# Second feed-forward: two groups of gate and up products made token tile by token tile

### Which function is being tuned?

```python
def _L0_ffn_ref(x, gate_w, up_w, down_w, gate_s, up_s, down_s):
    ...
    g = jnp.einsum('th,ih->ti', xf, gate_w) * gate_s      # HIDDEN 256, INTER 704
    u = jnp.einsum('th,ih->ti', xf, up_w) * up_s
    hdn = jax.nn.silu(g) * u
    out = jnp.einsum('ti,hi->th', hdn, down_w) * down_s
...
x = x + _L0_attn_b_ref(_layernorm(x, axis=-1), ...)
x = x + _L0_ffn_ref(_layernorm(x, axis=-1), ...)
```

### Which lines change?

On VectorE, tile 0 is normalised before tile 1 is added, and tile 0's low part is made before tile 1 is normalised. On TensorE, groups 0 and 1 are made for tile 0 (128 columns) and then for tile 1, in the order shown, each with waits for its own tile's inputs; groups 2 to 5 stay whole. The filler transposes go from 14 to 6 and from 5 to 2.

```diff
-        def gate_up(t, low):
+        def gate_up(t, low, columns=slice(0, QN)):
...
-                        mm = nc.tensor.matmul(dst[t % 2], wt[:, kk, w], xt[:, kk, :],
+                        mm = nc.tensor.matmul(dst[t % 2][:, columns], wt[:, kk, w], xt[:, kk, columns],
                                               start=(not low and n == 0 and kk == 0), stop=(low and kk == KD - 1))
...
-        keep_busy(L, self.y[0], 14)
+        keep_busy(L, self.y[0], 6)
 
         pe.wait_ge(self.attention_added, NOWN)
+        def by_tile(n, t):
+            pe.wait_ge(self.xt_hi_done, n + 1)
+            gate_up(t, False, self.tokens(n))
+            pe.wait_ge(self.xt_lo_done, n + 1)
+            return gate_up(t, True, self.tokens(n))
+
         turn_in(0)
-        keep_busy(L, self.y[0], 5)
+        keep_busy(L, self.y[0], 2)
+        by_tile(0, 0)
         turn_in(1)
+        by_tile(0, 1)
         for t in range(FT + 1):
-            if t == 0:
-                pe.wait_ge(self.xt_hi_done, NOWN)
-            elif t >= 2:
+            if t < 2:
+                by_tile(1, t).then_inc(self.gu_done, 1)
+            else:
 
                 pe.wait_ge(self.hid_done, t - 1)
-            gate_up(t, False)
-            if t == 0:
-                pe.wait_ge(self.xt_lo_done, NOWN)
-            gate_up(t, True).then_inc(self.gu_done, 1)
+                gate_up(t, False)
+                gate_up(t, True).then_inc(self.gu_done, 1)
...
             for n, t in enumerate(OWN):
+                if n == 1:
+                    normalise(L, dve, norm, OWN[0:1], 0, 3)
                 dve.wait_ge(y_done, n + 1)
                 nc.vector.tensor_tensor(L.tile(t), L.tile(t), y_b[n][:, 0:D], ALU.add).then_inc(x_added, 1)
                 dve.wait_ge(x_added, n + 1)
                 statistics(L, dve, norm, [t], n, HALF + n + 1)
-            normalise(L, dve, norm, OWN[0:1], 0, 3)
+            own_ffn.input_lo(dve, 0)
             normalise(L, dve, norm, OWN[1:], 1, 4)
-            own_ffn.input_lo(dve, 0)
             own_ffn.input_lo(dve, 1)
```

### Where does the old version spend its time?

How to read it: one execution, slowest core, us unless ns; L and a number is a source line. 1 busy time by engine, 2 the same in 40 slices (tenths; PEclk the granted TensorE clock), 3 DMA queues, 4 the chain that set the end, 5 groups by cost and what they waited for, 6 DMA issues and landing times.

```text
span 222.3 us, 4776 instructions; the slowest of 8 cores (219.7 to 222.3 us)
## 1 busy us (share of the span) xinstructions
PE 206.4 (93%) x1731; PEld 178.7 (80%) x1731; DVE 149.1 (67%) x395; ACT 129.5 (58%) x270; POOL 96.9 (44%) x154
## 2 busy tenths in 40 slices
PE   6699999898999999999999988999999998989994
PEld 5479988586888988888778667898888876889893
DVE  1756322896578365657879767898989988744453
ACT  2454765636434332344375488999999996822351
POOL 3426399652020000900456629788887962002000
PEclk9799999999999999999999996999999999999999
DMA  6988496002992000000000008999999999500001
GB/s 147 240 231 206 106 224 137 1 4 53 325 289 91 0 0 3 0 1 0 4 0 3 0 2 186 123 244 185 259 147 257 179 162 246 112 3 0 0 3 47
DMA packets 69112, 23.47 MB, mean 106 GB/s; under 512 B 58720, under 2 KB 69088, under 8 KB 69088
## 3 DMA queue, kind: packets, MB, share of 16 engines
q1 hardware_dynamic: 69088, 23.16, 49.6%
HBM read 11.36 MB, written 0.26 MB: 52 GB/s over the span
## 4 chain that ended last, share of the span: by engine, by line
PE 39%; DMA 5%; DVE 4%; issue 2%; ACT 1%; POOLq 0%; DVEq 0%; POOL 0%; ACTq 0%
PE pair L1677 12%; PE one L1711 6%; PE pair L1096 4%; PE pair L1662 3%; PE pair L1770 3%; DMA b_p_lo<-wide 2%; PE pair L1630 2%; DMA b_p_hi<-wide 2%; PE one L759 2%; PE one L1677 2%; PE one L1105 2%; PE pair L772 1%; DVE wide L1391 1%; PE pair L1619 1%; PE pair L1642 1%
## 5 line engine op out<-in xcount | busy, mean ns | idle before, releaser
L165 POOL TENSOR_TENSOR ln_var_eps<-ln_mv,eps 128x1 f32<-128x1 f32 (+3 forms) x13 | 2.7, 205 | 75.9 <-DVE ln_mv L158 75.7
L1677 PE MATMUL pair<-b_kq 128*128 128x512 f32 x120 | 33.2, 417 | 1.0 <-DVE wide L1391 0.8
L1677 PEld LDWEIGHTS pair<-b_kq 128*128 128x128 f32 x120 | 21.9, 194 | 5.6 <-POOL b_kq L1289 1.0
L1711 PE MATMUL one<-b_v,b_p_hi 128*128 128x64 f16 x384 | 19.1, 193 | 1.9 <-DMA b_p_lo<-wide 1.5
L1711 PEld LDWEIGHTS one<-b_v,b_p_hi 128*128 128x128 f16 x384 | 17.3, 98 | 3.5 <-issue 2.4
L1297 POOL TENSOR_TENSOR wide<-wide 128x512 f16<-128x512 f32 x14 | 16.2, 1158 | 6.4 <-ACT wide L1560 4.1
L1391 DVE TENSOR_TENSOR wide<-pair,wide 128x1024 f16<-128x1024 f32 x15 | 18.3, 1221 | 0.7 <-DMA b_p_lo<-wide 0.5
L1711 PE MATMUL one<-b_v,b_p_lo 128*128 128x64 f16 x192 | 18.5, 193 | 0.0
L930 ACT ACTIVATE f_gate<-pair,gate_s 128x512 f32<-128x512 f32 (+1 forms) x12 | 8.3, 690 | 16.8 <-PE pair L967 16.8
L967 PE MATMUL pair<-f_xt_hi,gu_hi 128*128 128x512 f32 x44 | 17.6, 400 | 0.3 <-ACT f_xt_hi L923 0.3
L1541 ACT ACTIVATE pair<-pair,b_neg_max 128x1024 f32<-128x1024 f32 x15 | 16.3, 1085 | 2.0 <-DVE b_neg_max L1373 1.8
(11 more groups left out here) (227 smaller groups left out, 612.4 us busy)
## 6 DMA issues: line engine op xcount, KB each, us to landing
wide<-in_w_proj SPq DMA_DIRECT2D x1, 2048.0 KB, 13.7
wide<-in_w_dq_nope_t SPq DMA_DIRECT2D x1, 1536.0 KB, 6.9
x_res<-in_x SPq DMA_DIRECT2D x3, 256.0 KB, 7.1
wide<-in_gate_t SPq DMA_DIRECT2D x2, 320.0 KB, 6.3
wide<-in_up_t SPq DMA_DIRECT2D x2, 320.0 KB, 3.9
wide<-in_down_t SPq DMA_DIRECT2D x1, 640.0 KB, 5.3
w_dk<-in_w_dk_nope_t SPq DMA_DIRECT2D x1, 512.0 KB, 8.5
w_dv<-in_w_dv_t SPq DMA_DIRECT2D x1, 512.0 KB, 10.1
```

Source lines behind the costliest of these rows:

```text
L1677: mm = nc.tensor.matmul(s_b[i][h % 2][:, a, :], q[:, h % 2, own], keys[:, a * CH:(a + 1) * CH], start=(n == 0), stop=(n == len(terms) - 1))
L1711: mm = nc.tensor.matmul(dst, pr[:, h % PT, first_block[i] + k, :], v16[:, k, v:v + RKV], start=(k == 0 and n == 0), stop=(k == last and n ...
```

### How long did it take before?

| | us |
|---|---|
| median of 3 runs (224.45 to 225.59) | 224.46 |
| profiled execution's own time | 224.07 |
| its span on the slowest core, core 3 | 222.3 |
| spans of all cores | 219.7 to 222.3 |
| TensorE busy, whole span | 206.4 (93%) |
| VectorE busy | 149.1 (67%) |
| ScalarE busy | 129.5 (58%) |
| GpSimd busy | 96.9 (44%) |
| TensorE busy, 203.4 to 206.8 | 2.92 of 3.40 |
| TensorE busy, 209.0 to 211.0 | 2.00 of 2.00 |

### Faster or slower?

The kernel now needs 0.53% more time.

The kernel now takes 225.62 us in the median (20 runs, 224.39 to 226.69); the kernel before took 224.13 us beside it (20 runs, 223.57 to 225.59). The ratio is 1.0053, 95% interval 1.0037 to 1.0069: slower by about 0.0053 x 224.13 = 1.2 us. The two medians lie further apart, 1.49 us; the ratio is estimated from the fast runs (all 20 before, 19 of 20 after), whose means, 224.28 and 225.49 us, lie 1.2 apart.

What follows compares the result with a forecast made beforehand. TensorE's stream was taken to bound the kernel: from 205.3, four groups of 1.4 us and about 0.25 for second transposes end near 211.2 against 209.7, so 224.46 + 1.5 = 226.0 us; 80% range 223.7 to 226.9.

Steps and rivals of the forecast that it cites:

- main cause: TensorE, groups 0 and 1: four half-width groups of twelve replace two whole ones, each still 1.4 us; plus 1.5 us.
- the fillers: TensorE, before tile 0's transposes: filler transposes cut from 14 to 6 no longer stand in the way.
- The way to the other side: TensorE, tile 0's groups: half-width products about 0.06 us fit the wait, kernel about 223.7 us; chance of faster 0.12.
- a floor per load of 32-bit weights: TensorE products: 64-column products and 128-column transposes cost 0.12 us each, 256 columns no more, so weight loading sets a floor.
- the half-width group: TensorE, groups 0 and 1: twelve half-width products were to cost 1.4 us, like a whole group.
- the slip of the addition: VectorE: tile 1's addition waits behind tile 0's normalisation (about 0.4 us), slipping from 203.44 to about 203.97.
- the groups that were replaced: TensorE, whole groups 0 and 1 before the change: 1.4 us each from 206.93, so group 2 starts near 209.7.
- The rival that fell: VectorE: the addition's slip and following waits cost the time, not the products; posed with the experiments, no chance given.

### Why was the prediction right on the sum, and where its terms were off?

The prediction was 226.0 us, 1.5 us above the 224.46 us known then; measured were 225.62 us and a ratio of 1.0053, which is 1.2 us. Direction and main cause held; three terms were off, and one thing said of the fillers holds only with the rest of the change. That the two medians lie 1.49 us apart, so near the forecast of 1.5, is partly luck: the changed stage itself grew by 1.0 us, and the ratio's interval, 0.8 to 1.5 us, covers both.

**The main cause: a product of 128 token columns costs nearly as much as one of 256.** In the changed kernel twelve half-width products take 1.34 us (0.112 each), twelve whole ones 1.40 to 1.43 (0.117 to 0.119). From their first product to group 2, groups 0 and 1 took 2.92 us before (206.93 to 209.85) and 5.61 after (205.33 to 210.94), the second tile's transposes now among them: 2.69 us more of TensorE. With the halves put alone into the old kernel, everything else as before, the stage behind the output projection went from 15.6 to 18.1 us and the kernel's ratio was 1.0124. The way to the other side that the prediction named, half-width products at about 0.06 us and a kernel of 223.7 us, is ruled out by this.

**What the change gains against it.** Tile 0's products start 1.79 us after the projection instead of 3.53, that is 1.74 us sooner: they do fill the old wait. So group 2 starts 2.69 - 1.74 = 0.95 us later, and the whole stage measured 1.0 us longer (16.6 instead of 15.6). From the first of these products to the last one of the stage TensorE's stream is unbroken in both kernels, so the end moves with it.

**Why half a product is not half the price.** The prediction read a floor per load of 32-bit weights from transposes and from 64-column products at 0.12 us. The runs showed it directly: with weights of 128 columns a product took 0.112 us for 128 token columns and 0.110 for 64, and with weights of 64 columns 0.060. The page TensorE: Matmul & The Clock Gate of the Trainium skill (section LDWEIGHTS) prices a weight load by the weights' columns, P / 1.2 in nanoseconds; worked out from that page, as an estimate, 128 columns are 107 ns and 64 are 53. The 110 to 112 ns of the traces agree with the first within 5 ns. The 60 lie 7 ns above the second, but they may as well be the price of the 128 columns streamed there, which no run here separates.

**Off: the half-width group.** It was priced at 1.4 us, like a whole one, and measured 1.34: four groups were taken 0.24 us too dear. The 0.12 us that were read for a transpose, 1.69 us for fourteen, held the tail of the last one. With VectorE's order alone put into the old kernel, the same fourteen took 1.52 us from the first one's start to the next instruction's (204.90 to 206.42 on core 1), 0.109 each.

**Off: the slip of the addition.** Tile 1's addition was to wait 0.53 us for tile 0's normalisation; it started 0.41 us after the projection instead of 0.04, so the slip was 0.37. Two reasons show in the trace. Tile 0's inverse deviation was ready 0.05 us after the projection's last product (203.59 against 203.54), where the trace of the kernel before had 0.12. And the addition starts at 203.95, 0.08 us before the normalisation's 203.62 + 0.41 = 204.03, where the estimate had put one whole duration behind the other. Of these 0.16 us 0.11 reached the products, as the way from the addition to the first product took 1.38 us (203.95 to 205.33) where 1.33 had been taken: that product was forecast 1.90 us after the projection and came after 1.79.

**Off: the groups that were replaced.** Two whole groups were taken as 2.8 us and took 2.92: from its first product to the next group, the first one behind the wait takes 1.51 and the second 1.41. The unrounded sum, 205.3 + 4 x 1.4 + 0.25 - (206.93 + 2.8) = 1.42 us, less 0.24, 0.11 and 0.12, is the 0.95 by which group 2 came later.

**The rival that fell.** That the slip of the addition, and not the products, costs the time is not so. VectorE's new order alone, with the fillers kept, lengthened the stage by 0.4 us (15.6 to 16.0 on eight cores). With the split kept and VectorE's order put back, the stage was 17.25 us on the six cores that kept their clock, 0.6 longer than in the changed kernel: there the new order helps. The two parts do not add up, since each is worth something else without the other.

**Right here, but not in general: the fillers.** That 6 and 2 filler transposes in place of 14 and 5 only clear the way holds because tile 0's products come at once: in the profiled execution the granted clock stays at 1.00 in the stage on all cores. The runs show what TensorE did before the clock fell, by its busy time in the 3.5 us behind the projection, which is the length of the old wait:

| kernel | TensorE busy in 3.5 us, all eight cores | cores whose clock fell to 0.50 |
|---|---|---|
| before | 2.92 to 2.93 | none |
| changed | 2.95 to 3.02 | none |
| whole groups, long fillers, VectorE's new order | 2.73 to 2.74 | none |
| split, short fillers, VectorE's old order | 2.31 to 2.32 | two of eight |
| whole groups, short fillers, VectorE's new order | 1.75 to 1.76 | six of eight |

The fall cost the stage 4.8 us (22.1 instead of 17.25) with the split and 1.5 us (17.4 instead of 15.9) with the whole groups. On the cores that kept their clock TensorE had been busy just as little, so the busy time alone does not say which core falls. Of the changed kernel's other executions only each core's mean clock over the whole span is on record (0.968 to 1.000), so it is not shown that the clock held in this stage in all of them.

### What carries over to other kernels?

Before a product is split to start half of it early, find out what sets its price: here, with 32-bit weights of 128 columns and the granted clock at 1.00, products of 64, 128 and 256 streamed columns cost 0.11 to 0.12 us alike, so every half costs nearly a whole product more. Such a split pays only as far as the wait that it fills is longer than the products it adds; here the products began 1.74 us sooner and took 2.69 longer. And fillers go with the order of the work around them: change them only together with what replaces them.

### What did the runs show of the hardware that was not expected?

A TensorE without a gap can lose its clock. In the kernel before with group 2 alone cut into 48 products of 64 token columns, the granted clock fell on seven of eight cores. On core 7 the products of the feed-forward begin at 205.76 and the 64-column ones at 208.69:

```profile
core 7: us, PE busy (x), PEclk, DMA share, GB/s
208.40:211.00 2.60, 2.60 (x26) 1.00 0.02 6
211.00:212.00 1.00, 1.00 (x10) 0.77 0.00 0
212.00:216.00 4.00, 4.00 (x21) 0.50 0.00 0
216.00:220.00 4.00, 4.00 (x20) 0.50 0.00 0
```

TensorE was busy throughout these rows and went to half its clock (1.2 GHz) for some 10 us; the stage took up to 4.7 us more (24.25 against 19.55 on the core that kept its clock). With the same number of products of 128 token columns and 64-column weights, and with the groups whole, no core lost it in this stage. One execution of each was profiled, and why the narrow products lose the clock is open. At half the clock half-width and whole products start at the same pitch, 0.213 us: on core 2 of the run with the split and VectorE's old order ten half-width products took 2.13 us, and on core 0 of the run with whole groups and short fillers four whole ones took 0.85.
